# Moving the last weighted sum and the output projection of a batch into the next batch's iteration of a software-pipelined attention

## The edit

For `kind = 1` only:

- `weighted(c, 3)` and `projected(c)` leave the end of iteration i and run in iteration i + 1, on batch `f = i - 1` there. The third weighted sum is now the last work on TensorE in an iteration, the fourth stands behind `extra_scores` of the next batch, and the projection is cut into four pieces of 4 matmuls that alternate with units of maxima and scores.
- The PSUM banks are dealt out anew: maxima alternate between psA and psB, five of eight score units go through psC, queries' projection through psD, keys' through psA, values' through psB; three of four weighted sums use psE and one psD.
- The queues of VectorE and ScalarE follow that order; `projections(a, 0)` is cut in two.
- The factor 0.5 of the register rows is no longer applied to `ot` ahead of the projection but to the projection's result, in the residual addition (`half` holds 0.5 for the register rows and 1.0 elsewhere), so one step of `mix` is gone and the residual is two instructions of 256 columns in place of one of 512.

```diff
@@ -294,14 +294,17 @@
                 nc.vector.memset(shift[:, :], 0.5 * NORM_BITS * float(np.log(2.0))).then_inc(built, 1)
                 nc.vector.memset(W["xrow"][:, 0, :], 0.0).then_inc(built, 1)
                 nc.vector.memset(W["xrow"][:, 1, :], NEG).then_inc(built, 1)
+                nc.vector.memset(W["half"][:, :], 1.0).then_inc(built, 1)
                 v.wait_ge(loaded, 16 * len(wloads))
+                v.wait_ge(built, 10 + 2 * NGEN + NV)
+                nc.vector.memset(W["half"][0:REG, :], 0.5).then_inc(built, 1)
                 nc.vector.tensor_copy(identb[:, :], ident).then_inc(built, 1)
@@ -382,12 +385,12 @@
                 kb, h0 = ((0, 0), (1, 0), (0, 4), (0, 8), (1, 8), (0, 12))[n]
                 return kb, h0, 8 if kb else 4, P if kb else 0
 
-            psW = (psD, psE, psD, psE) if kind else (psD, psE, psE, psD)
-            psN, psP = (psE, psD) if kind else (psD, psE)
+            psW = (psE, psE, psD, psE) if kind else (psD, psE, psE, psD)
+            psN, psP = (psD, psD) if kind else (psD, psE)
             exps_for = (2, 4, 6, 8) if kind else (2, 3, 5, 6)
             if kind:
-                buf_max, buf_score = (psA, psA, psC, psB, psB, psA, psC, psB), (psC, psB, psA, psC, psC, psB, psA, psC)
-                buf_x, buf_xmax, buf_q, buf_k, buf_v = psB, psA, psA[:, 0:512], psB[:, 0:512], psC
+                buf_max, buf_score = (psA, psB) * 4, (psC, psC, psC, psC, psC, psB, psA, psC)
+                buf_x, buf_xmax, buf_q, buf_k, buf_v = psC, psA, psD[:, :], psA[:, 0:512], psB
             else:
                 buf_max, buf_score = (psA, psC, psB, psA, psC, psB), (psB, psA, psC, psB, psA, psC)
                 buf_q, buf_k, buf_v, buf_norm = psA[:, 0:512], psA[:, 512:1024], psC, psA
@@ -578,19 +581,22 @@
                                                 AX.X, ALU.max, negate=True).then_inc(max_done.sem, 1)
 
                     def mix(j):
+
                         v.wait_ge(head_out.sem, head_out.at(j, G4))
                         nc.vector.tensor_tensor(ot[:, :, 0:REG], ot[:, :, 0:REG], ot[:, :, S:S + REG],
-                                                ALU.add).then_inc(mixing.sem, 1)
-                        v.wait_ge(mixing.sem, mixing.at(j, 1))
-                        nc.vector.tensor_scalar(ot[:, :, 0:REG], ot[:, :, 0:REG], 0.5, None,
-                                                ALU.mult).then_inc(mixed.sem, 1)
+                                                ALU.add).then_inc(mixed.sem, 1)
 
                     def residual(j):
                         v.wait_ge(proj_mm.sem, proj_mm.at(j, 1))
                         if kind:
                             v.wait_ge(biased.sem, biased.at(j, 1))
-                        hrow = hres[:, :, :].rearrange("p (b t) e -> p b (t e)", t=TT)[:, j, :]
-                        nc.vector.tensor_tensor(hrow, psP[:, :], hrow, ALU.add).then_inc(added.sem, 1)
+                            nc.vector.scalar_tensor_tensor(hres[:, j * TT, :], psP[:, 0:E], W["half"][:, 0:1], hres[:, j * TT, :],
+                                                           ALU.mult, ALU.add).then_inc(added.sem, 1)
+                            nc.vector.tensor_tensor(hres[:, j * TT + 1, :], psP[:, E:2 * E], hres[:, j * TT + 1, :],
+                                                    ALU.add).then_inc(added.sem, 1)
+                        else:
+                            hrow = hres[:, :, :].rearrange("p (b t) e -> p b (t e)", t=TT)[:, j, :]
+                            nc.vector.tensor_tensor(hrow, psP[:, :], hrow, ALU.add).then_inc(added.sem, 1)
 
                     for i in range(-4, B + 2):
                         c, b, a, l, f = i, i + 1, i + 3, i + 4, i - 1
@@ -638,40 +644,36 @@
                             if i == -1:
                                 guides()
                         else:
+                            if live(f):
+                                sums(f, 2)
                             if live(b):
                                 extra_terms(b)
-                                for n in range(3):
+                                maximum(b, 0)
+                            if live(f):
+                                scaled(f, 2)
+                            if live(b):
+                                maximum(b, 1)
+                            if live(f):
+                                sums(f, 3)
+                            if live(b):
+                                maximum(b, 2)
+                                maximum(b, 3)
+                            if live(f):
+                                scaled(f, 3)
+                                mix(f)
+                            if live(b):
+                                for n in range(4, 8):
                                     maximum(b, n)
+                                extra_maximum(b)
+                            if live(f):
+                                residual(f)
+                            if live(b):
+                                maxima_split(b)
                             if live(c):
                                 sums(c, 0)
-                            if live(b):
-                                maximum(b, 3)
-                            if live(c):
                                 scaled(c, 0)
-                            if live(b):
-                                maximum(b, 4)
-                            if live(c):
                                 sums(c, 1)
-                            if live(b):
-                                maximum(b, 5)
-                            if live(c):
                                 scaled(c, 1)
-                            if live(b):
-                                maximum(b, 6)
-                            if live(c):
-                                sums(c, 2)
-                            if live(b):
-                                maximum(b, 7)
-                            if live(c):
-                                scaled(c, 2)
-                            if live(b):
-                                extra_maximum(b)
-                                maxima_split(b)
-                            if live(c):
-                                sums(c, 3)
-                                scaled(c, 3)
-                                mix(c)
-                                residual(c)
 
                 @blk.scalar
                 def _(act):
@@ -776,6 +778,8 @@
 
                     def extra_exponentials(j):
                         act.wait_ge(x_score.sem, x_score.at(j, 1))
+                        if j:
+                            act.wait_ge(pv_mm.sem, pv_mm.at(j - 1, G4))
                         nc.scalar.activation(prob[:, :, :, S:SX],
                                              buf_x[:, 0:TT * H * XQ].rearrange("p (t h x) -> p t h x", t=TT, h=H),
                                              ACT.Exp).then_inc(x_exp.sem, 1)
@@ -826,29 +830,32 @@
                             if i == -1:
                                 guides()
                         else:
+                            if live(f):
+                                inverse_sums(f, 2)
                             if live(c):
                                 extra_exponentials(c)
-                                for n in range(3):
-                                    exponentials(c, n)
-                                inverse_sums(c, 0)
-                                exponentials(c, 3)
+                            if live(f):
+                                inverse_sums(f, 3)
+                            if live(c):
+                                exponentials(c, 0)
                             if live(a):
                                 queries_read(a)
                             if live(c):
-                                exponentials(c, 4)
-                                inverse_sums(c, 1)
-                                exponentials(c, 5)
-                                exponentials(c, 6)
-                                inverse_sums(c, 2)
-                                exponentials(c, 7)
+                                for n in range(1, 5):
+                                    exponentials(c, n)
                             if live(a):
-                                keys_read(a)
+                                values(a)
                             if live(b):
                                 maxima_rows(b)
                             if live(c):
-                                inverse_sums(c, 3)
+                                inverse_sums(c, 0)
                             if live(a):
-                                values(a)
+                                keys_read(a)
+                            if live(c):
+                                exponentials(c, 5)
+                                inverse_sums(c, 1)
+                                exponentials(c, 6)
+                                exponentials(c, 7)
 
                 @blk.sync
                 def _(sp):
@@ -894,7 +901,7 @@
 
```

(144 more changed lines are left out.)

60 lines of the change are left out of this document (10 added, 50 removed).

## The program it belongs to

```python
    def _L0_ffn_ref(x, g_info, W_qkv, W_proj, b_proj):
        B, N, C, H, REG = (1, 2309, 256, 16, 5)
        ...
        def masked_attn(tok_mask):
            key_mask = jnp.concatenate([jnp.ones((Bx, REG), bool), tok_mask], axis=1)
            l = jnp.where(key_mask[:, None, None, :], logits, -jnp.inf)
            a = jax.nn.softmax(l, axis=-1)
            return jnp.einsum('bhqk,bkhd->bqhd', a, v)
        x_pos = masked_attn(pos)
        x_neg = masked_attn(~pos)
        reg_out = (x_pos[:, :REG] + x_neg[:, :REG]) * 0.5
        tok_out = jnp.where(pos[:, :, None, None], x_pos[:, REG:], x_neg[:, REG:])
        out = jnp.concatenate([reg_out, tok_out], axis=1).reshape(Bx, Nx, Cx)
        return out @ W_proj + b_proj
    ...
    h = h + _L0_ffn_ref(_layernorm(h, axis=-1), L0_ffn_g_info, L0_ffn_W_qkv, L0_ffn_W_proj, L0_ffn_b_proj)
```

## Baseline

| what | value |
|---|---|
| median of 3 runs | 2404.64 us (2404.36 to 2408.56) |
| profiled execution | 2403.83 us, span 2402.1 us |
| TensorE busy (matmul), VectorE, ScalarE, GpSimd | 2036.7, 1167.8, 865.9, 635.6 us |
| mean granted TensorE clock | 0.925 of full speed |
| second attention of layer 0: first and last `mix` (L585), 16 of them | 618.3 and 1094.9 us |
| in 780 to 940 us (160 us): TensorE, VectorE, ScalarE, GpSimd busy | 125.47, 88.55, 68.30, 36.09 us |

### Its profile

The page is one execution under the profiler, slowest core; times in us unless marked ns, Lnnn a source line. Parts: engine busy times, 40 slices in busy tenths (PEclk is TensorE's granted clock), DMA queues, the critical chain, the costliest instruction groups (busy, mean ns, idle before and its releaser), DMA issues. The chain is left out here.

```text
span 2402.1 us, 43354 instructions
## 1 busy us (share of the span) xinstructions
PE 2036.7 (85%) x17527; PEld 1461.6 (61%) x17527; DVE 1167.8 (49%) x2447; ACT 865.9 (36%) x1711; POOL 635.6 (26%) x610
## 2 busy tenths in 40 slices
PE   3799999966777777765999999999999996489992
PEld 2588888754555555544677777776677765445551
DVE  4467666642555555543323232233323227767776
ACT  1466666532344443442223333332223332023330
POOL 3434322203222122200222222222222220045551
PEclk9899999987999999987999999999999996599996
DMA  3655654406533455402000000000000005022226
GB/s 84 86 72 81 85 73 68 63 14 92 76 51 53 58 64 64 55 2 81 1 1 2 1 1 2 2 2 1 2 2 1 1 2 206 27 64 78 79 77 225
DMA packets 128830, 120.01 MB, mean 50 GB/s; under 512 B 14249, under 2 KB 119225, under 8 KB 128377
## 3 DMA queue, kind: packets, MB, share of 16 engines
q1 hardware_dynamic: 120281, 94.42, 23.3%
q0 software_dynamic: 8352, 22.82, 3.6%
HBM read 43.57 MB, written 21.89 MB: 27 GB/s over the span
## 5 line engine op out<-in xcount | busy, mean ns | idle before, releaser
L1705 POOL TENSOR_SCALAR_AFFINE_SELECT prob<-prob 128x768 f32<-128x768 f32 (+1 forms) x128 | 94.8, 741 | 647.6 <-ACT prob L1635 647.6
L1739 PE MATMUL psC<-hT,w 128*128 128x256 f32 x1024 | 255.9, 394 | 0.8 <-ACT hT L1617 0.8
L1739 PEld LDWEIGHTS psC<-hT,w 128*128 128x128 f32 x1024 | 186.4, 191 | 42.7 <-issue 21.7
L1523 DVE TENSOR_TENSOR kT<-psC,bk 128x512 f32<-128x512 f32 x64 | 44.3, 692 | 227.1 <-PE psC L1739 227.1
L1348 POOL CAST part<-qk 128x1024 bf16<-128x1024 f32 x32 | 33.2, 1036 | 434.9 <-ACT qk L747 407.4
L2305 PE MATMUL psA<-w_up,xT 128*128 x284 | 138.4, 610 | 1.4 <-ACT xT L2348 1.4
L1071 PE MATMUL psD<-wo,ot 128*128 128x256 f32 x256 | 93.1, 542 | 54.9 <-DVE ot L585 54.9
L1777 PE MATMUL psC<-w,hT 128*128 128x512 f32 x256 | 122.7, 612 | 0.0
L1071 PEld LDWEIGHTS psD<-wo,ot 128*128 128x128 f32 x256 | 71.7, 287 | 78.7 <-issue 53.1
L1865 PE MATMUL psC<-wo,ot 128*128 128x256 f32 x512 | 114.8, 382 | 1.4 <-DVE ot L1551 1.4
L546 DVE TENSOR_REDUCE nmax<-psA 128x4 f32<-128x1024 f32 (+1 forms) x80 | 97.5, 1219 | 34.6 <-PE psA L1003 19.6
(11 more groups left out here) (325 smaller groups left out, 4689.5 us busy)
## 6 DMA issues: line engine op xcount, KB each, us to landing
qst<-part SPq DMA_DIRECT2D x192, 128.0 KB
kst<-part SPq DMA_DIRECT2D x192, 128.0 KB
yk<-y_rows SPq DMA_DIRECT2D x16, 512.0 KB, 6.7
hT_all<-hT SPq DMA_DIRECT2D x16, 256.0 KB, 2.5
hT<-hT_all SPq DMA_DIRECT2D x16, 256.0 KB, 3.9
w_up<-in_mlp_w SPq DMA_DIRECT2D x8, 512.0 KB, 7.3
flat_rows<-z SPq DMA_DIRECT2D x8, 512.0 KB, 3.8
out_h<-hres SPq DMA_DIRECT2D x8, 512.0 KB, 4.8
```

The lines of the kernel that those rows point to most:

```text
L1705: nc.gpsimd.affine_select(tile, tile, pattern=[[0, 4], [1, nq]], compare_op=ALU.is_ge, fill=zero, base=0, channel_multiplier=-1).then_inc( ...
L1739: last = nc.tensor.matmul(bank[which][:, x * S:(x + 1) * S], w[:, which, d, c * P:(c + 1) * P], hT[:, d, at:at + S], start=(d == 0), stop= ...
```

## A guess before measuring

The prediction took TensorE's queue to bound the kernel. Its terms, 14 x 6.0 = 84 us won less 1.6 us x 14 = 22 us of new waits, net 62 us, took 2404.6 to 2342.6 us, 2312 to 2374 us in 8 cases of 10.

## Measured

The kernel now needs 5.0% less time.

| | before | after |
|---|---|---|
| median | 2406.6 us (2404.36 to 2408.95) | 2286.41 us (2285.2 to 2288.11) |
| ratio, 95% interval | | 0.9501 (0.9485 to 0.9517) |
| span of the profiled execution | 2402.1 us | 2284.7 us |
| `extra_scores` of the first and the last batch start at | 592.65 and 1076.11 us | 597.47 and 953.29 us |
| last residual addition of the stage starts at | 1100.9 us | 982.9 us |

What follows compares the result with a forecast made beforehand.

Steps and rivals of the forecast that it cites:

- TensorE bounds the stage: Where the change acts, TensorE's queue is busy most of each iteration of about 32 us; every other engine has slack.
- The wait ahead of the projection, 3.5 us in each iteration, goes: TensorE's wait for the last scaled sum and the mixing, 48.7 us in 14 iterations, is removed: 3.5 us per iteration.
- The slow clock under the projection goes: The 16 projection matmuls, 6.27 us at granted clock 0.59, would take 3.78 us: 2.5 us per iteration won.
- The wait ahead of the turned maxima stays at 2.1 us: The turning of the maxima still waits for their split, with the residual now ahead of it on VectorE: 2.1 us kept.
- 1.6 us of new waits per iteration: New TensorE waits at the iteration's start and before the first projection piece: 1.6 us x 14 = 22 us lost.
- The 0.6 us for the exponentials at the start: At an iteration's start the last exponentials must free psA and psB, behind a reciprocal: about 0.6 us of new waits.
- The 1 us ahead of the first projection piece: The first projection piece waits for scaling and mixing behind two reductions: 1 us of new wait per iteration.
- The score units in the single tile, counted as five: Five score units in psC make scores and exponentials alternate, covered by maxima and projection pieces.
- The other matmuls were taken to cost the same: TensorE's matmuls stay the same in number; no saving was counted for them.
- 14 iterations: The count that multiplied the per-iteration terms: 14 x 6.0 = 84 us won, 1.6 us x 14 = 22 us lost.
- The feared outcome: psC and VectorE's and ScalarE's in-order queues lock: eight steps wait 0.8 us more each, about 2412 us; slower 0.05.

## Looking back

### Why the prediction was wrong: the right chain, but only the waits that were named

The main cause: TensorE's queue bounds this stage, and in every iteration it stood still while VectorE and ScalarE finished the last weighted sum of the batch. The change puts the next batch's maxima, scores and projection between the weighted sum and each thing that needs it, and cuts the output projection into pieces which in turn cover the exponentials. With the cover taken out of the kernel after (the projection whole and directly behind its sum) the time was 2388.0 us in a single run against 2286.4 us: 102 us of the 120 are gone, 2.74 us of waiting, 1.6 us of slow records and 2.0 us of waits for exponentials in each iteration among them. About 6 us of the 102 come of that edit itself, where the queries' projection waits 0.47 us for the residual addition. With the move alone in the old banks and orders the time was 2364.8 us, 40 us less than before. So the move without the new order is worth 40 us, the new banks and order without the cover 17 us, and both together 120 us: the moved work needs places where nothing waits for its result, and the shared tile of scores needs work between its uses.

The steps of the prediction, one by one:

- **TensorE bounds the stage: right.** An iteration went from 32.45 to 23.81 us with the other engines' work nearly unchanged (VectorE 17.8 and 16.8 us busy of it).
- **The wait ahead of the projection, 3.5 us in each iteration, goes: right.** It was 3.54 us in each and is 0 in the steady iterations.
- **The slow clock under the projection goes: right in kind, 0.5 us too high.** The forecast took 2.5 us from one iteration where 16 records took 6.27 us at a granted clock of 0.59. They take 5.15 us at 0.71 in the next. The mean, from start to start, is 5.58 us before and 3.63 us after, so 1.95 us. That the idle time ahead causes it was shown by filling the wait with matmuls that compute nothing: the projection took 3.69 us at a clock of 1.00, and the kernel ran in 2384.8 us, 20 us faster. That the clock stays at 1.00 in the kernel after took more than the move: with the move alone the projection took 3.69 us, but in five iterations the values' projection behind the 1.91 us wait took 2.6 to 3.7 us in place of 1.99 us. The Trainium skill's page "TensorE: Matmul & The Clock Gate", section "What's actually happening", says that the throttled state is the default and that activity releases it; these runs agree.
- **The wait ahead of the turned maxima stays at 2.1 us: wrong.** It was 1.91 us in a steady iteration and went to 0.72 us, although the residual addition was put ahead of the split. Two things did it. From the start of the last unit of maxima to the turning now takes 4.19 us in place of 4.86 us: its reduction on VectorE starts 0.67 us behind that unit in place of 1.15 us, the last step of the split takes 0.19 us in place of 0.97 us, because it no longer meets GpSimd, and the residual addition costs 0.7 us of this again. And TensorE has 3.47 us of work to do in that time in place of 2.62 us, one weighted sum more.
- **1.6 us of new waits per iteration: wrong in its larger part.** The 0.6 us for the exponentials at the start came (0.64 us). The 1 us ahead of the first projection piece did not: in an iteration of the kernel after the mixing ended at 743.57 us, and the piece started at 743.72 us without idle time, behind maxima and scores. The score units in the single tile, counted as five, are six.
- **Nothing was counted for the small waits of before, for a reduction or an exponential: the largest omission.** They were 1.73 us per iteration, and the new dealing of banks and the new order leave only the 0.64 us just named.
- **The other matmuls were taken to cost the same: wrong by 0.87 us.** They are the same in number and need that much less per iteration from start to start. The rows show where such time can sit: of a group of four matmuls the next group starts 0.44 us after its start when nothing waits, and the group itself ends 0.60 us after its start. A wait is counted from that end, so each costs up to 0.16 us more than it shows, and five fewer waits make 0.8 us. That is an estimate from these rows; no run took it apart.
- **14 iterations: too few.** The 14 are the waits that fell into the stretch that was read. The stage has 15 intervals between 16 batches, and all 15 became shorter.

Per steady iteration the forecast said 4.4 us and 8.64 us were measured. The difference: 1.2 us for the turning, 2.7 us for the other waits (1.6 us more were forecast, 1.1 us fewer measured), 0.9 us for the matmuls around them, less 0.5 us for the clock. Over the whole stage the 15 intervals lost 127.7 us, the last batch took 4.5 us more, and the stage began 4.8 us later; that makes 118 us, and the two profiled spans differ by 117 us. The forecast looked at the two largest waits and left the list below them, which here held 1.73 us more in every iteration.

The feared outcome was that the single score tile and the in-order queues of VectorE and ScalarE lock together, 0.8 us at each of eight steps. It did not come. What there is of it is small and covered: with the projection in one piece, two units per iteration waited 0.68 us each and the kernel took 2309.3 us, 23 us more than with pieces.

### What to carry to other kernels

Where an in-order queue bounds a pipelined loop, price every wait in one iteration, small ones at reused banks too, and not just the largest: whoever deals the order anew removes them together, and a wait can cost more than it shows, as here the 1.95 us of slow clock behind the largest one. Deferring a chain of results into the next iteration pays only as far as independent work stands between each producer and consumer there; the same move was worth 40 us in the old order and 120 us in the new one. A wait shortened by a swap can come back further on: with the turning of the maxima alone moved behind the values' projection, the wait ahead of it fell from 1.91 to 0.19 us, the one ahead of the projection grew from 3.54 to 4.57 us, and the kernel took 2408.3 us, no less than before (2405.3 us). So look at what the shifted instructions will meet on the engines beside them.

### What the runs showed of the hardware

- VectorE instructions with all operands in SBUF were held while a GpSimd instruction ran, and ended 0.03 to 0.05 us after it. In the kernel before, this made the mixing addition (128x20) take 1.07 us in 12 iterations of 16 and 0.71 us in one, against 0.18 us in the rest, and the last step of the split 0.97 us in 13, against 0.19 us; TensorE waits for both. VectorE instructions that read PSUM were not held: reductions beside GpSimd's work took 1.20 to 1.23 us as elsewhere. Before, VectorE and GpSimd:

```profile
845.56 1.07 DVE L582 TENSOR_TENSOR ot<-ot 128x20 f32<-128x20 f32 x1
```

```profile
845.33 1.26 POOL L1356 TENSOR_TENSOR hres<-hres,bproj 128x512 f32<-128x512 f32 x1
```

  After, the same addition takes 0.18 us in the steady iterations and the split's steps 0.16 to 0.19 us; a copy off the path takes 0.98 us in their stead:

```profile
736.82 0.98 DVE L575 COPY qst<-qst 96x128 bf16<-96x128 bf16 x1
...
743.39 0.18 DVE L586 TENSOR_TENSOR ot<-ot 128x20 f32<-128x20 f32 x1
```

  The Trainium skill's page "SBUF — State Buffer", section "SBUF: two separate sides", states that a VectorE operation in a two-port mode, or one with two SBUF inputs beside a GpSimd operation that reads SBUF, and the GpSimd operation take an exclusive lock on one shared port pair, and that the later one is blocked until the first is done. The ends of these instructions agree; no view shows in which mode the held copy ran. No run moved GpSimd's work alone, so how much of the 120 us this is stays open; by the rows it is at most 0.9 us of each of the two waits.
- The granted clock under the same 16 records alternated from iteration to iteration (0.58 and 0.71 in two that follow each other), and with it the iteration, 33.0 and 31.9 us. With one of the two idle stretches filled, or covered by the move alone, it fell at times behind the other one: the values' projection took 3.66 us in place of 1.99 us. With that stretch down to 0.72 us, in the kernel after, the clock stayed at 1.00. A price for the clock read from one iteration can be off by a quarter.
- A float32 matmul of the program stands in the records as two, so 16 records of 128x256 are 8 instructions of the program; the filler of 16 took 7.17 us, that of 8 took 3.72 us.
